# Local convolution in two halves: other columns for the group products and normalisations, and five residual tiles in the ring

## What was changed

Columns of the group products and normalisations, and the ring.

The group product of sample 8 moves ahead of the first column, and those of samples 9 to 15 ahead of columns 7, 14, ..., 49. The normalisations of samples 8 to 15 move behind columns 8, 15, ..., 57. The ring has five tiles, and the last wait counts the stores of each tile, since 16 samples don't divide by five.

```diff
-RING = 4
+RING = 5
+GROUP_EVERY = 7
+NORM_LAG = 8
...
             for u in range(RING):
-                sp.wait_ge(x2_stored[u], 32 * (B // RING))
+                sp.wait_ge(x2_stored[u], 32 * len(range(u, B, RING)))
...
             for w in range(W):
                 keep(0, w)
-                if w % 8 == 7:
-                    normalise(NB + w // 8)
+                later, early = divmod(w - NORM_LAG, GROUP_EVERY)
+                if early == 0 and 0 <= later < NB:
+                    normalise(NB + later)
...
-            for n in range(NB):
+            for n in range(NB + 1):
                 group(n)
             pe.wait_ge(bands.loaded, 8 * 16)
             pe.wait_ge(normed, NB)
             for w in range(W):
+                if w and w % GROUP_EVERY == 0 and w // GROUP_EVERY < NB:
+                    group(NB + w // GROUP_EVERY)
                 taps_of(0, w)
-                if w % 8 == 7:
-                    group(NB + w // 8)
```

## The program it belongs to

```python
# x: the sum after layer 0; _L1_conv_ref: the sweeps
x = x + _L1_conv_ref(_gn(x), ...)          # residual sum: "x2" in the kernel
x = x + _L2_conv_ref(_gn(x), ...)          # uses v = _gn(x) and the local convolution of v

def _gn(v, G=32, eps=1e-05):               # normalise per sample and group of 2 channels
    g = v.reshape(B_, G, C_ // G, H_, W_)
    m = jnp.mean(g, axis=(2, 3, 4), keepdims=True)
    s = jnp.var(g, axis=(2, 3, 4), keepdims=True)
    return ((g - m) / jnp.sqrt(s + eps)).reshape(v.shape)

# in _L2_conv_ref
lepe = lax.conv_general_dilated(vimg, lepe_w, (1, 1), 'SAME', feature_group_count=c)
lepe = lepe + lepe_b[None, :, None, None]
```

## Baseline

| what | value |
|---|---|
| median of 3 runs (lowest to highest) | 3271.61 us (3265.3 to 3272.46) |
| profiled execution, its own time | 3280.53 us |
| span of its trace | 3278.6 us |
| PE busy | 2784.9 us (85%) |
| DVE busy | 2158.0 us (66%) |
| ACT busy | 1364.8 us (42%) |
| `local_part` in the trace, from first load to last product | 1390.9 to 1716 us |

### Its profile

How to read it: one execution, slowest core, us unless ns; L and a number is a source line. 1 busy time by engine, 2 the same in 40 slices (tenths; PEclk the granted TensorE clock), 3 DMA queues, 4 the chain that set the end, 5 groups by cost and what they waited for, 6 DMA issues and landing times. The chain is left out here.

```text
span 3278.6 us, 71293 instructions
## 1 busy us (share of the span) xinstructions
PE 2784.9 (85%) x25684; PEld 2498.5 (76%) x25684; DVE 2158.0 (66%) x5052; ACT 1364.8 (42%) x2113; POOL 251.6 (8%) x633
## 2 busy tenths in 40 slices
PE   5777759999999999906697998984999999999791
PEld 3555649999999999902235777774999999999791
DVE  6777746666666666683203888886666666666864
ACT  3666642236642222233333666662224663222120
POOL 1000010000000000052200110111000000000502
PEclk9888879999999999957797999997999999999795
DMA  4333320000000000093106687756000000000659
GB/s 85 78 77 77 90 101 16 0 0 0 0 0 0 0 0 0 4 256 100 51 6 92 93 117 113 102 86 98 13 0 0 0 0 0 0 0 0 109 96 147
DMA packets 745179, 164.55 MB, mean 50 GB/s; under 512 B 738800, under 2 KB 739440, under 8 KB 740208
## 3 DMA queue, kind: packets, MB, share of 16 engines
q1 hardware_dynamic: 618496, 136.60, 21.3%
q10 hardware_dynamic: 126576, 26.41, 5.3%
HBM read 95.87 MB, written 67.11 MB: 50 GB/s over the span
## 5 line engine op out<-in xcount | busy, mean ns | idle before, releaser
L280 PE MATMUL L_conv<-L_x_hi,L_w_hi 128*128 128x256 f32 x5040 | 1254.0, 284 | 70.4 <-DVE L_w_lo L246 40.0
L280 PE MATMUL L_conv<-L_x_hi,L_w_lo 128*128 128x256 f32 x5040 | 1252.8, 284 | 0.0
L280 PEld LDWEIGHTS L_conv<-L_x_hi,L_w_hi 128*128 128x128 f32 x5040 | 961.2, 191 | 73.5 <-issue 40.1
L165 ACT ACTIVATE L_row_b<-S,L_bias 128x256 f32 (+1 forms) x1008 | 514.0, 510 | 1182.4 <-DVE L_x_hi L219 1160.8
L280 PEld LDWEIGHTS L_conv<-L_x_hi,L_w_lo 128*128 128x128 f32 x5040 | 959.8, 190 | 0.0
L229 DVE SCALAR_TENSOR_TENSOR S<-L_conv,L_neg_bias,L_row_b 128x256 f32 x1008 | 487.5, 484 | 515.6 <-PE L_conv L284 514.5
L284 PE MATMUL L_conv<-L_x_lo,L_w_hi 128*128 128x256 f32 x5040 | 773.4, 285 | 6.4 <-DVE L_x_lo L221 6.4
L284 PEld LDWEIGHTS L_conv<-L_x_lo,L_w_hi 128*128 128x128 f32 x5040 | 678.0, 191 | 8.5 <-DVE L_x_lo L221 8.5
L221 DVE TENSOR_TENSOR L_x_lo<-S,L_x_hi 128x256 fp32r<-128x256 f32 x1016 | 452.7, 446 | 34.7
L219 DVE TENSOR_SCALAR L_x_hi<-S 128x256 fp32r (+1 forms) x1016 | 318.2, 313 | 35.3
L611 PE MATMUL dc_conv<-dc_xz_hi,dc_w_hi 128*128 128x512 f32 x384 | 176.4, 459 | 96.9 <-DVE dc_w_lo L729 96.9
(11 more groups left out here) (178 smaller groups left out, 2886.1 us busy)
## 6 DMA issues: line engine op xcount, KB each, us to landing
dc_raw<-x SPq DMA_DIRECT2D x32, 512.0 KB, 6.7
x_scratch<-dc_raw SPq DMA_DIRECT2D x16, 1024.0 KB, 7.4
lp_xr<-x_scratch SPq DMA_DIRECT2D x16, 1024.0 KB, 6.1
x_scratch<-lp_xr SPq DMA_DIRECT2D x32, 512.0 KB, 6.0
at_res<-x_scratch SPq DMA_DIRECT2D x32, 512.0 KB, 10.5
x_scratch<-at_res SPq DMA_DIRECT2D x64, 256.0 KB, 5.6
fs_buf<-x_scratch SPq DMA_DIRECT2D x32, 512.0 KB, 6.2
at_G<-x_scratch ACTq DMA_DIRECT2D x56, 256.0 KB, 5.5
```

Source lines behind the costliest of these rows:

```text
L165: nc.scalar.activation(row_b[p][:, :, :], line(k, at_step(k, i), p), ACT.Identity, bias=bias[:, k:k + 1]).then_inc(row_b_ready[p], 1)
L280: nc.tensor.matmul(out, w[:, k, s * P:(s + 1) * P], x_hi[p][:, s:s + J, :], start=(s == 0 and n == 0), stop=False)
```

## A guess before measuring

No engine is full; a chain through four sets the pace. The first half falls from 160 us to 89 us (78 columns, 5 slow first columns, 6 waiting), 71 us less: 3201 us expected, between 3186 and 3222 us.

## Timing with the edit

Change in run time: -2.4%.

The changed kernel takes 3192.59 us (median of 4 runs, 3191.36 to 3194.03) against 3272.03 us of the kernel before in the same comparison: ratio 0.9756, 95% interval 0.9732 to 0.9779. That is 79 us less.

The account below looks back on a forecast made before the run.

Parts of the forecast that it names:

- The main cause: First half of the local convolution: group product right ahead of its normalisation makes engines wait in turn; half takes about 160 us.
- the slow products of 1.22 us: First half, after TensorE's standstill of 7.48 us: its pair of products takes 1.22 us where it had taken 0.70 us.
- The sum: First half after the change: 78 us columns, 5 us slow first columns, 6 us waiting; 89 us for 160 us, 71 us less.
- the eight passes of ScalarE: First half: passes of 3.8 us against a lead of three to four columns, 0.5 to 1 us waiting each, 6 us.
- the slow first columns: Start of the first half: first columns at the slow pace cost perhaps 5 us.
- A column: First half: each column takes 1.22 us, 78 us of columns in all, as in the second half's same 64 columns.
- The second half only moves forward: Second half of the local convolution, 78 us, and later layers: they only start earlier.
- The stretch ahead of the columns: Before the first half: its start at 1478 us stays, since eight normalisations still precede it.
- The rival: First half: five tiles don't suffice, later samples go in series, 8 x 26 = 208 us, 3320 us in all; slower 0.02.
- VectorE's pace: First half: VectorE spends 7.9 us on a sample and gets seven columns, 8.5 us, for it: just enough.

## Afterwards

### Why the prediction was right

**The main cause** was named rightly. In the kernel before, each group product stood directly ahead of the normalisation that needs it, and ScalarE, TensorE and VectorE waited in turn while scale and shift were made; ScalarE's wait was some 8 us for each of six samples and 4.4 us for the last two. With the products alone moved one slot earlier, four tiles and old places of the passes kept, the kernel took 3203.3 us, and the first half of the local convolution fell from 159.8 to 84.7 us; the whole change brings it to 80.1 us and the kernel to 3192.59 us. The rest, 4.6 us of the half, is nearly all the last pass (TensorE stood 4.28 us for it): it moved from behind the last column of the half to behind column 57, so that it no longer stands between the halves.

**The 80 us have two parts.** TensorE stood still for 55.5 us of the 160 us that the first half took before, and not at all in the 80 us after. The other 24.5 us or so are columns that took longer, nearly all of them behind a standstill: 2.17 us each at a granted clock of 0.50, against 1.195 us at 1.00, that is 1.2 GHz against 2.4 GHz. That these come from the standing was shown with spare products, whose result nothing reads: put on TensorE where it had stood, with ScalarE's waits as they were, they kept the granted clock at 1.00 once the first columns were over, the stage became 19.7 us shorter, and the kernel took 0.9946 of the time before (0.9932 to 0.9961). The Trainium skill (TensorE: Matmul & The Clock Gate, section "HAM oscillation — how this bites in real kernels") describes this: a TensorE that waits between groups of products falls back to the lower clock and starts each group slowly. The trace agrees, with 0.73 as the mean granted clock of the half before and 0.97 after. The prediction had the slow products of 1.22 us, but no term of its own for them; they are within its 160 us.

**The sum** gave 89 us for the first half and 71 us less in all; measured were 80.1 us and 79 us less. The term that was mis-sized most: the eight passes of ScalarE were to cost 0.5 to 1 us of waiting each, 6 us. They cost nothing. From pass to pass there are 8.59 us, which is seven columns of 1.195 us and a group product of 0.22 us. Four tiles give 4 x 1.195 = 4.8 us of room, since the column under way when the pass begins counts too, and the pass and the first write-back need 3.9 + 0.4 us. Second, the slow first columns were put at 5 us; three columns took 5.65 us in place of 3.6 us, so about 2.1 us. A column was put at 1.22 us (64 in 78 us) and takes 1.195 us (76.5 us); left out were seven group products, 1.5 us. 76.5 + 2.1 + 1.5 = 80.1 us.

**"The second half only moves forward"** was nearly right: it became 1.7 us shorter, because the last pass ahead of it and the two slow columns behind that pass are gone. The stretch ahead of the columns became 1.5 us shorter; what made it so is not shown.

**The rival**, that five tiles don't suffice and each sample goes in series, did not come about; even four suffice: with four tiles in the changed kernel the ratio to before was 0.9762 against 0.9756 with five. Five tiles alone, in the old order, left the waits of 7.85 us as they were and the kernel at 3277 us.

**VectorE's pace**, 7.9 us a sample against seven columns, was just enough, as forecast: VectorE still waits for the group product, 6.97 us for that of sample 9 and 0.53 us for that of sample 10.

### What to carry to other kernels

Where engines work in program order, a small product that starts a chain through other engines belongs ahead of its use by more than the chain's length, filled with the bulk work: here eight or nine columns of 1.2 us for a chain of 8 us; with a lead of five columns the half became 4.0 us longer again. Count with a standstill of TensorE the columns behind it that run at the lower clock: here 55.5 us of standing went with some 24 us of slower columns. A pass on the engine that empties the PSUM tiles was free here as long as it and one write-back, 4.3 us, were shorter than the four columns that fill the tiles, 4.8 us; a wait of 0.40 us more ahead of one pass already let TensorE stand for 0.26 us.

### What the runs showed of the hardware beside

The chain took 8 us and not 4.4 us because of one GpSimd instruction: an operation on one element per partition that takes 0.19 us elsewhere took 3.65 us when VectorE's sum of 2048 elements started just ahead of it. The timeline of the kernel before, behind the product of sample 8 and then, at 1614.34 us, the same operation for sample 14, with no sum beside it:

```profile
1492.67 3.60 DVE L962 TENSOR_TENSOR lp_xr<-lp_xr,S 128x2048 f32<-128x2048 f32 x1
1492.69 3.65 POOL L351 TENSOR_TENSOR lp_sq_pool<-lp_three_halves,lp_sq_pool 128x1 f32<-128x1 f32 x1
...
1496.41 0.19 POOL L353 TENSOR_TENSOR lp_guess<-lp_guess,lp_sq_pool 128x1 f32<-128x1 f32 x1
...
1614.34 0.19 POOL L351 TENSOR_TENSOR lp_sq_pool<-lp_three_halves,lp_sq_pool 128x1 f32<-128x1 f32 x1
```

For the last two samples, which have no such sum beside them, ScalarE waited 4.4 us in place of 7.85 us: the 3.45 us less are what the one operation had taken more. The Trainium skill (SBUF — State Buffer, section "Who interferes with whom") says that a VectorE instruction with two inputs in SBUF contends with a GpSimd instruction that reads SBUF, and that such contention is an exclusive lock. The trace agrees, with 3.65 us beside a sum of 3.60 us; no run here took the sum away from one of the other samples.

Behind a standstill of 2.6 us the clock was sometimes lower and sometimes not: in the kernel before with eleven spare products in most standstills, a pair of products took 1.22 us behind 2.56 us of idle time and 0.70 us behind 2.57 us.
